# Softmax denominators of two attention layers taken by TensorE with a ones matrix, and the division put behind the value product

**Profile.** One profiled execution on the slowest core, in us unless ns is written; L12 is line 12 of the kernel. 1 busy time (PEld: TensorE's weight loads), 2 busy tenths in 40 slices (PEclk: granted clock), 3 DMA queues, 4 the chain that ended last, 5 costly groups with the idle time before them and its releaser, 6 DMA issues. The chain is left out here.

```text
span 4285.3 us, 63647 instructions
## 1 busy us (share of the span) xinstructions
PE 3843.5 (90%) x22048; PEld 2339.0 (55%) x22048; DVE 3023.3 (71%) x3152; ACT 1342.8 (31%) x2021; POOL 1888.0 (44%) x1456
## 2 busy tenths in 40 slices
PE   8999719999998799999889999978999719999999
PEld 6777503433433667777566777756777503333433
DVE  4666548999996667777466777643666548999996
ACT  3555301111111433343243433323555301111111
POOL 2555425555554134444313444332555425555554
PEclk9999859999999799999979999998999858999999
DMA  3665545565563312222221222123666545655663
GB/s 115 228 226 219 207 156 178 185 194 175 182 193 105 100 57 75 78 82 67 80 93 57 77 83 76 65 83 104 225 223 226 204 159 171 192 184 178 187 194 105
DMA packets 270803, 620.08 MB, mean 145 GB/s; under 512 B 34144, under 2 KB 37216, under 8 KB 270592
## 3 DMA queue, kind: packets, MB, share of 16 engines
q1 hardware_dynamic: 270592, 617.26, 43.4%
HBM read 380.71 MB, written 236.45 MB: 144 GB/s over the span
## 5 line engine op out<-in xcount | busy, mean ns | idle before, releaser
L1123 DVE CUSTOM_DVE_ANT_0 l3r_g<-l3r_g,l3r_pv,l3r_cf 128x1024 f32<-128x1024 f32 x512 | 674.5, 1339 | 77.1 <-PE l3r_pv L985 52.8
L1123 DVE CUSTOM_DVE_ANT_0 l0r_g<-l0r_g,l0r_pv,l0r_cf 128x1024 f32<-128x1024 f32 x512 | 674.1, 1339 | 75.0 <-PE l0r_pv L985 43.7
L985 PE MATMUL l3r_pv<-l3r_x,l3r_wv 32*128 32x512 f32 x1024 | 262.1, 511 | 25.5 <-POOL l3r_wv L910 20.2
L997 PE MATMUL l3r_py<-l3r_g,l3r_cd 128*32 128x512 f32 x2048 | 283.7, 627 | 0.7 <-POOL l3r_cd L923 0.7
L985 PE MATMUL l0r_pv<-l0r_x,l0r_wv 32*128 32x512 f32 x1024 | 260.0, 507 | 26.2 <-POOL l0r_wv L910 20.3
L997 PE MATMUL l0r_py<-l0r_g,l0r_cd 128*32 128x512 f32 x2048 | 280.3, 620 | 1.5 <-POOL l0r_cd L923 1.5
L985 PEld LDWEIGHTS l3r_pv<-l3r_x,l3r_wv 32*128 32x128 f32 x1024 | 97.7, 188 | 329.2 <-issue 224.6
L985 PEld LDWEIGHTS l0r_pv<-l0r_x,l0r_wv 32*128 32x128 f32 x1024 | 96.9, 186 | 326.3 <-issue 223.9
L1862 POOL TENSOR_TENSOR l1h_st<-l1h_veps,l1h_mhalf 128x1 f32<-128x1 f32 x32 | 17.6, 549 | 352.8 <-DVE l1h_veps L1750 352.8
L1862 POOL TENSOR_TENSOR l2h_st<-l2h_veps,l2h_mhalf 128x1 f32<-128x1 f32 x32 | 17.6, 549 | 351.6 <-DVE l2h_veps L1750 351.6
L101 PE MATMUL l2h_ps_p<-l2h_xh,l2c_wh 128*128 128x512 f32 x384 | 163.6, 426 | 8.8 <-DVE l2h_xl L1776 8.3
(11 more groups left out here) (425 smaller groups left out, 10009.6 us busy)
## 6 DMA issues: line engine op xcount, KB each, us to landing
xhl_s<-l0a_xo SPq DMA_DIRECT2D x128, 512.0 KB, 4.6
l0r_x<-xhl_s SPq DMA_DIRECT2D x128, 512.0 KB, 11.7
xhl_s<-l3a_xo SPq DMA_DIRECT2D x128, 512.0 KB, 4.6
l3r_x<-xhl_s SPq DMA_DIRECT2D x128, 512.0 KB, 11.5
gate_s<-l0a_gate SPq DMA_DIRECT2D x64, 256.0 KB, 2.9
dx_s<-l0a_dx SPq DMA_DIRECT2D x32, 512.0 KB, 5.0
l0r_crow<-feed_s SPq DMA_DIRECT2D x64, 256.0 KB
l0r_dx<-dx_s SPq DMA_DIRECT2D x32, 512.0 KB, 13.4
```

Of the source, the lines that this page charges most:

```text
L985: last = pe.matmul(pv[j % 2][:, h * HALF:(h + 1) * HALF], wv[r, q, 2 * t + j % 2, :], x[r, q, t, j % 2, :], start=True, stop=True)
L997: last = pe.matmul(py[j * JW:(j + 1) * JW, h * HALF:(h + 1) * HALF], cd[:, q, t, j, :], g[:, t, j, h * HALF:(h + 1) * HALF], start=t == 0, ...
L1123: dve._custom_dve(bass.dve_ops.TENSOR_ADD_SAT, out=g[:, t, j, :], in0=g[:, (t - 1) % TS, j, :], in1=pv[j % 2][:, :], s0=cf[:, q, t, 0, j:j ...
```

**Starting point.**

| what | value |
|---|---|
| median of 3 runs | 4280.39 us (4280.31 to 4287.19) |
| the profiled execution, its time | 4287.19 us |
| its span in the trace | 4285.3 us, granted clock 0.935 |
| TensorE busy | 3843.5 us, 90% |
| VectorE busy | 3023.3 us, 71% |
| ScalarE busy | 1342.8 us, 31% |
| GpSimd busy | 1888.0 us, 44% |

**Computes.**

```python
q = heads(einsum('bsh,oh->bso', x, q_weight) * q_dc[:, None, :])
k = heads(einsum('bsh,oh->bso', x, k_weight) * k_dc[:, None, :])
v_flat = einsum('bsh,oh->bso', x, v_weight) * v_dc[:, None, :] * s2[:, None, :]
v = heads(v_flat)
attn = softmax(einsum('bhqd,bhkd->bhqk', q, k) * scale, axis=-1)
out = einsum('bhqk,bhkd->bhqd', attn, v).transpose(0, 2, 1, 3).reshape(B, S, H)
out = einsum('bsh,oh->bso', out, w_weight) * w_dc[:, None, :]
skip = einsum('bsh,oh->bso', v_flat, u_weight) * u_dc[:, None, :]
return out + skip
```

**Change tried.** The exponentials are transposed without being scaled, so `turn` waits for ScalarE's exponential. The value product then gives unscaled sums. After its four matmuls, `values` issues four more with the same moving operand and a stationary matrix of ones, 128x32, so that the row sums arrive in PSUM in the layout of the output, repeated over the 32 features of a head. The output bank `ps_o` now holds two sequences of products and two of sums, and is drained twice per tile. VectorE drains it (`finish`: a reciprocal of 128x256 and a product into `o`), where ScalarE copied it once (`keep_o`). `share` and its tile `sm` are gone.

```diff
--- before.py
+++ after.py
@@ -1202,6 +1202,7 @@
         Q, K, V, W, U = range(5)
         LEAD, TAIL = 5, 7
         ident = ph.sb("ident", [P, P])
+        ones = ph.sb("ones", [P, DH])
         mhalf = ph.sb("mhalf", [P, 1])
         x = ph.sb("x", [P, 4, DM])
         s1 = ph.sb("s1", [P, 2, DM])
@@ -1217,7 +1218,6 @@
         vl = ph.sb("vl", [P, 2, NG, S], F32R)
         v = ph.sb("v", [P, 2, TB, P])
         mx = ph.sb("mx", [P, 2, HG, TB])
-        sm = ph.sb("sm", [P, 2, 2, HG, 2])
         e = ph.sb("e", [P, 2, 2, HG, 2, S])
         pt = ph.sb("pt", [P, 2, HG, S])
         rec = ph.sb("rec", [P, 2 * S])
@@ -1252,9 +1252,8 @@
             "xt_mm", "u_mm", "w_mm", "q_mm", "k_mm", "v_mm", "vt_mm", "s_mm", "t_mm", "pv_mm"))
         xn_ok, xh_ok, exp_ok, pt_ok, kt_ok, v_ok, vh_ok, oh_ok = (ph.sem(n) for n in (
             "xn_ok", "xh_ok", "exp_ok", "pt_ok", "kt_ok", "v_ok", "vh_ok", "oh_ok"))
-        bn, var_ok, xl_ok, mx_ok, sub_ok, sm_ok, rec_ok, en_ok, o_ok, qt_ok, vt_ok, tu_ok, tw_ok = (ph.sem(n) for n in (
-            "bn", "var_ok", "xl_ok", "mx_ok", "sub_ok", "sm_ok", "rec_ok", "en_ok", "o_ok", "qt_ok", "vt_ok", "tu_ok",
-            "tw_ok"))
+        bn, var_ok, xl_ok, mx_ok, sub_ok, rec_ok, o_ok, qt_ok, vt_ok, tu_ok, tw_ok = (ph.sem(n) for n in (
+            "bn", "var_ok", "xl_ok", "mx_ok", "sub_ok", "rec_ok", "o_ok", "qt_ok", "vt_ok", "tu_ok", "tw_ok"))
         xs_ok, rs_ok, nm_ok, vl_ok, ol_ok, au_ok, aw_ok = (ph.sem(n) for n in (
             "xs_ok", "rs_ok", "nm_ok", "vl_ok", "ol_ok", "au_ok", "aw_ok"))
         block = ph.block()
@@ -1376,7 +1375,7 @@
         @block.tensor
         def _(pe):
             pe.wait_ge(const, 32)
-            pe.wait_ge(setup, 1)
+            pe.wait_ge(setup, 2)
             pe.wait_ge(styled, 1)
 
             def sum_columns(c):
@@ -1458,7 +1457,7 @@
             def turn(k, u):
                 if not k.inside():
                     return
-                pe.wait_ge(en_ok, k.count(2, u // 2 + 1))
+                pe.wait_ge(exp_ok, k.count(2, u // 2 + 1))
                 if u == 0:
                     pe.wait_ge(v_ok, k.count(1, 1))
                 else:
@@ -1471,10 +1470,14 @@
                 if not k.inside():
                     return
                 pe.wait_ge(pt_ok, k.count(4, u + 1))
-                if u == 0:
-                    at_least(pe, o_ok, k.count())
+                if u % 2 == 0:
+                    at_least(pe, o_ok, k.count(2, u // 2))
+                c = u % 2 * S
                 for h in range(HG):
-                    last = pe.matmul(ps_o[h * DH:(h + 1) * DH, u * S:(u + 1) * S], v[:, k.mod(2), u, h * DH:(h + 1) * DH],
+                    pe.matmul(ps_o[h * DH:(h + 1) * DH, c:c + S], v[:, k.mod(2), u, h * DH:(h + 1) * DH],
+                              pt[:, u % 2, h, :], start=True, stop=True)
+                for h in range(HG):
+                    last = pe.matmul(ps_o[h * DH:(h + 1) * DH, 2 * S + c:3 * S + c], ones[:, :],
                                      pt[:, u % 2, h, :], start=True, stop=True)
                 last.then_inc(pv_mm, 1)
 
@@ -1586,14 +1589,6 @@
                 at_least(act, pv_mm, k.count(4, -4))
                 act.activation(v[:, k.mod(2), :, :], ps_t[:, :].rearrange("p (b s) -> p b s", b=TB), ACT.Copy).then_inc(v_ok, 1)
 
-            def keep_o(k):
-                if not k.inside():
-                    return
-                act.wait_ge(pv_mm, k.count(4, 4))
-                if k.mod(4) == 0:
-                    at_least(act, ol_ok, k.count(1, -4))
-                act.activation(o[:, k.parity(), k.mod(4), :], ps_o[:, :], ACT.Copy).then_inc(o_ok, 1)
-
             def high_v(n):
                 if not n.inside():
                     return
@@ -1606,7 +1601,7 @@
                 if not n.inside():
                     return
                 b = n.mod(4)
-                act.wait_ge(o_ok, n.tile().count(1, 4))
+                act.wait_ge(o_ok, n.tile().count(2, 8))
                 at_least(act, w_mm, n.count(1, -1))
                 act.activation(oh[:, n.mod(2), :, :], o[:, n.parity(), :, b * S:(b + 1) * S], ACT.Copy).then_inc(oh_ok, 1)
 
@@ -1643,7 +1638,6 @@
                 keep_pt(g, 2)
                 keep_pt(g, 3)
                 keep_k(p)
-                keep_o(g)
                 keep_v(p)
                 if p.first(-1):
                     high_weight(4)
@@ -1656,6 +1650,7 @@
 
         @block.vector
         def _(dve):
+            dve.memset(ones[:, :], 1.0).then_inc(setup, 1)
             dve.memset(mhalf[:, :], -0.5).then_inc(setup, 1)
 
             def chain(ins):
@@ -1776,16 +1771,17 @@
                 dve.tensor_tensor(xl[:, :, b * S:(b + 1) * S], bank(p, name)[:, :].rearrange("p (k s) -> p k s", k=KD),
                                   xh[:, :, b * S:(b + 1) * S].bitcast(F32), ALU.subtract).then_inc(xl_ok, 1)
 
-            def share(k, half):
+            def finish(k, pair):
                 if not k.inside():
                     return
-                block, total = e[:, k.mod(2), half, :, :, :], sm[:, k.mod(2), half, :, :]
-                dve.wait_ge(exp_ok, k.count(2, half + 1))
-                dve.reduce_sum(total, block, AX.X).then_inc(sm_ok, 1)
-                dve.wait_ge(sm_ok, k.count(2, half + 1))
-                dve.reciprocal(total, total).then_inc(rec_ok, 1)
-                dve.wait_ge(rec_ok, k.count(2, half + 1))
-                dve.tensor_tensor(block, block, total.unsqueeze(3).to_broadcast([P, HG, 2, S]), ALU.mult).then_inc(en_ok, 1)
+                dve.wait_ge(pv_mm, k.count(4, 2 * pair + 2))
+                at_least(dve, o_ok, k.count(2, pair))
+                dve.reciprocal(rec[:, :], ps_o[:, 2 * S:4 * S]).then_inc(rec_ok, 1)
+                dve.wait_ge(rec_ok, k.count(2, pair + 1))
+                if k.mod(4) == 0 and pair == 0:
+                    at_least(dve, ol_ok, k.count(1, -4))
+                dve.tensor_tensor(o[:, k.parity(), k.mod(4), pair * 2 * S:(pair + 1) * 2 * S], ps_o[:, 0:2 * S], rec[:, :],
+                                  ALU.mult).then_inc(o_ok, 1)
 
             def keep_q(p):
                 k = p.plus(1)
@@ -1840,9 +1836,9 @@
                     add_eps()
                 if p.first(2):
                     row_factors()
-                share(p, 0)
+                finish(g, 0)
                 keep_q(p)
-                share(p, 1)
+                finish(g, 1)
                 if p.first(-1):
                     skip_factor()
                     low_weight(3)
@@ -1852,7 +1848,7 @@
 
         @block.gpsimd
         def _(pool):
-            pool.wait_ge(setup, 1)
+            pool.wait_ge(setup, 2)
 
             def factors(n):
                 if not n.inside():
```

**After the run.** The edit cost 0.98% of the run time.

The kernel after takes 4325.68 us (median of 4 runs, 4320.41 to 4326.63), against 4281.62 us before (median of 4): slower, ratio 1.0098 with a 95% interval of 1.0081 to 1.0115. That is about 42 us, less than half of the 97 us that the added matmuls were forecast to cost.

What follows compares the result with a forecast made beforehand. The prediction took TensorE to bound the attention layers: 4280 us plus 97 for the added matmuls, plus 8 for the new wait, minus 8 for relief, gives 4377 us, between 4350 and 4402 us.

Steps and rivals of the forecast that it cites:

- TensorE sets the pace: In both attention layers: TensorE busy 388.64 of 400 us in a steady stretch, so only work added to it lies on the path.
- the price of a ones group: Four added matmuls in each values step on TensorE: 0.36 to 0.43 us, over 256 groups 92 to 110 us, taken as 97.
- The wait for the drained output bank: Third values step waits for VectorE to finish the first pair; fits except in 16 bursts at 0.5 us, costing 8 us.
- The relief: TensorE idle time in both attention layers taken back through VectorE work lighter by some 1.5 us per tile: 8 us, at most some 35.

**Why the prediction was wrong.**

**What held.** The forecast said that TensorE sets the pace in the attention layers, so that four more matmuls in each of 256 values steps lie on the path and the work taken from VectorE and ScalarE does not. This is so: with the ones matmuls alone added, the old VectorE work kept, the kernel took 0.9% more than before, and with the VectorE and ScalarE side of the change alone (no ones matmuls) it took 0.1% less, not to be told from nothing. The direction, slower, was right.

**The step that failed: the price of a ones group.** The forecast took 0.36 to 0.43 us for a group, from the start of the value product to the start of the next transposes, and so 92 to 110 us in all. That figure contained a change of the array's shape, from 128 rows by 32 columns to 128 by 128. Directly behind another narrow group a group adds only 0.22 us to the timeline (0.58 us for both, where one took 0.36 us). In two pairs of kernels TensorE's work differs by the ones matmuls alone. The kernel before with an unused tile of ones took 0.9967 of before, and with the ones matmuls too 1.0090: 1.2%, or 53 us (give or take 12). The change without its ones matmuls took 0.9990 of before, and with them 1.0098: 1.1%, or 46 us (give or take 9). That is 0.18 to 0.21 us for each of 256 groups. The main cause of the outcome is these 46 to 53 us; the 97 us of the forecast were mis-sized by the change of shape, counted 256 times and never added. When the same ones groups were moved behind the transposes, so that each has to change the shape for itself, the kernel took 65 us more than the kernel after, and a steady period rose from 20.15 to 21.48 us, which is 0.33 us for each group; the trace has 0.14 us of it on the way out of the narrow shape and 0.17 us on the way in. This agrees with the Trainium skill, "TensorEngine Tiling (Array Packing)", Key Properties, which says that changing the tiling mode, not just the tile, drains the TensorE. The trace shows the price, not the drain itself.

**A term that the forecast did not have: where the tiles lie.** The new tile of ones takes 128 bytes of each partition ahead of nearly all other tiles of the attention layer. Allocated and filled in the kernel before, but not used, it made that kernel 14 us faster (ratio 0.9967, 0.9955 to 0.9980), with a steady period of 19.28 instead of 19.41 us. With the tile allocated last in the kernel after, a steady period rose from 20.15 to 20.25 us, which confirms it from the other side, though the total time did not resolve that. The change also removes a tile of 128 bytes (the old row sums), so behind that place the two shifts cancel. The traces follow this: in the change without its ones matmuls the V projection, whose inputs had moved, went from 2.975 to 2.938 us, and the W projection, whose inputs had not, stayed at 2.951 us. So an accident of placement hid up to 14 us of the cost of the ones matmuls; the periods account for 6 to 7 of the 14 us, and for the rest no cause is shown. Why the large matmuls follow each other faster stays open.

**The wait for the drained output bank.** The forecast had VectorE's drain (2.2 us) too late in 16 bursts, 8 us in all. There it didn't come: with the reciprocal left out the bursts stayed at 24.35 us and the plain periods at 20.15 us. What it overlooked are the ends of the layers, where no projection stands between the values steps (the steps that multiply the transposed exponentials by v). There the third step waits 1.84 us for VectorE, twice per layer, and TensorE runs at the lower clock for some microseconds behind three of these four waits (granted clock 0.50 between 2105 and 2110 us). The two ends take 12 us more than before, and with the reciprocal left out 10.8 us less than after, with the clock at 1.00. The size of the term was near, its place was wrong, so that the size came out was luck.

**The relief.** The forecast credited 8 us for waits that a lighter VectorE would shorten. There was next to none: the kernel before with an unused tile of ones had 19.28 us in a steady period, the change without its ones matmuls 19.25 us. Only at the start of a layer did one period lose 0.8 us (17.8 to 17.0 us). The burst shows it too: TensorE's wait there for the rounded remainders of the inputs is 1.15 us both before and in the change without its ones matmuls, so lighter VectorE work did not shorten it. It shrinks to about 0.8 us only where ones matmuls stand in front of it, with the old VectorE work as with the new, because TensorE comes later. That is most of the reason why a burst grows by 0.31 us and a plain period by 0.74 us.

**The sum as measured.** The ones matmuls add 53 us, the VectorE and ScalarE side about 10 us (0.9990 against 0.9967, with the tile of ones in both; the intervals are almost as wide as that, and the trace puts it at the ends of the layers), and placement takes 14 us. That makes +49 us, where +42 us were measured; with the 46 us of the other pair the terms give the +42 us by construction. The 7 us between the two are within the intervals. The size of a ones group is an average: in the traces it costs 0.20 us in a plain period and 0.10 us in a burst (19.28 to 20.09 us and 23.93 to 24.35 us with the ones matmuls alone added). The rest of the 53 us includes one or two periods in the middle of each layer that took 2.6 to 5.2 us longer than their like with the ones matmuls, and at most 1.2 us longer without. TensorE waited there for nothing that the profile names, and ran at the lower clock behind it. Every kernel with ones matmuls had such a longer wait in the middle of a layer, and it stays unexplained.

**What to carry to other kernels.**

Read the price of an added group of matmuls from its neighbourhood: a narrow group behind another narrow one costs much less than the same group alone between full-width matmuls, so keep groups of one shape together. Look at how a pipeline fills and drains as well as at its steady period, because there a slower drain of a bank is exposed, and the clock may fall with it. When a change allocates a tile, run the old kernel with the tile allocated and unused; otherwise some 0.3% of placement can pass for an effect of the change. A tile that the change removes shifts the others just as well.

**What the runs showed of the hardware.**

A 128 byte shift of the tiles in memory changed the time of unchanged TensorE work: a period of 19.41 us became 19.28 us, and the projection whose inputs were shifted went from 2.975 to 2.938 us. Why is not shown.

A change of the array's shape costs time at both ends of a group of narrow matmuls, at the upper clock: 0.14 us on the way out and 0.17 us on the way in, from the kernel after and the one with each ones group moved behind the transposes.

GpSimd's two-input operations on 128x512 fp32 were slowed by VectorE's work. In the groups of GpSimd between 1600 and 2000 us (busy us, mean ns), in the kernel before:

```profile
L1896 POOL TENSOR_TENSOR l1h_ol<-l1h_o,l1h_oh 128x512 fp32r<-128x512 f32 x19 | 37.2, 1960 | 0.0
```

In the kernel after:

```profile
L1892 POOL TENSOR_TENSOR l1h_ol<-l1h_o,l1h_oh 128x512 fp32r<-128x512 f32 x19 | 24.5, 1289 | 0.0
```

The same instruction takes 1.96 us on average before and 1.29 us after. With the ones matmuls added but VectorE's scaling of the exponentials kept it was 2.04 us; with the VectorE side of the change and no ones matmuls 1.29 us. So it is the removed VectorE work. The Trainium skill, "GPSIMD Engine Reference", Specifications, says that GpSimd contends for its SBUF interfaces with VectorE instructions that have two SBUF inputs; the removed scaling of 128x1024 is one (it read the exponentials and their factors, both in SBUF), and the new product, with one input in PSUM, is not, so the trace agrees; no run took out the scaling alone. GpSimd was not on the path in the steady periods, and the 32 us that it gained in 400 us bought nothing there. At the end of a layer TensorE's wait for GpSimd's `vl` fell from 2.3 to 0.9 us.
